# A state-space block with experts on one core: the decay buffer is laid out in another order

### What does this kernel compute?

```python
h = _layernorm(x) * (1 + ca) + sa
xs = silu(conv(h @ in_proj_w.T ...)); z = ...
A = -exp(clip(A_log, -5.0, 2.0))                      # (D, N) = (128, 32)
Bm = xs @ B_w.T + B_b; Cm = xs @ C_w.T + C_b          # (.., N)
dt = clip(softplus(xs @ dt_w.T + dt_b), 0.001, 0.2)   # (.., D)

def step(state, inp):                                 # state (32, D, N), 256 steps
    x_t, dt_t, B_t, C_t = inp
    A_bar = exp(dt_t[:, :, None] * A[None])
    B_bar = dt_t[:, :, None] * B_t[:, None, :]
    state = clip(state * A_bar + B_bar * x_t[:, :, None], -10.0, 10.0)
    y = einsum('bn,bdn->bd', C_t, state)
    return state, y

x = x + ga * layernorm((y * silu(z)) @ out_w.T + out_b + h) ...
h = _layernorm(x) * (1 + cb) + sb
y = _gelu(xt @ W1) @ W2 + sum_e cw[:, e] * (_gelu(xt @ Wu[e]) @ Wd[e])
x = x + gb * y
```

### What was edited?

The buffer `decay` held, for each partition, step, sequence and state, in that order (N = 32 innermost). It now holds half chunk, sequence within a group of four (i, BQ = 4), state (n), step within the half (t, HT = 8), group (g, BG = 8). One exponential now writes four rows of 64 adjacent elements and reads `dt` in steps of four elements, where it wrote single elements 32 apart and read adjacent ones. A turn of one step and group loads 128 weight columns that lie 64 elements apart, where they were adjacent.

```diff
-        decay = sb("decay", [P, T, NB, N])
+        decay = sb("decay", [P, 2, BQ, N, HT, BG])
...
                 for n in range(n0, n1):
-                    nc.scalar.activation(decay[:, half * HT:(half + 1) * HT, :, n],
-                                         dt[:, half * HT * NB:(half + 1) * HT * NB].rearrange("p (t b) -> p t b", b=NB),
+                    nc.scalar.activation(decay[:, half, :, n, :, :],
+                                         dt[:, half * HT * NB:(half + 1) * HT * NB]
+                                         .rearrange("p (t g i) -> p i t g", g=BG, i=BQ),
                                          ACT.Exp, scale=neg_a[:, n:n + 1]).then_inc(decay_made[half], 1)
...
                 for g in range(BG):
                     last = nc.tensor.transpose(decay_ps[:, g, :],
-                                               decay[:, k, g * BQ:(g + 1) * BQ, :].rearrange("p b n -> p (b n)"), ident[:, :])
+                                               decay[:, k // HT, :, :, k % HT, g].rearrange("p i n -> p (i n)"), ident[:, :])
                 last.then_inc(decay_turned, 1)
```

### What did one profiled run look like?

How to read it: one execution, slowest core, us unless ns; L and a number is a source line. 1 busy time by engine, 2 the same in 40 slices (tenths; PEclk the granted TensorE clock), 3 DMA queues, 4 the chain that set the end, 5 groups by cost and what they waited for, 6 DMA issues and landing times.

```text
span 1766.7 us, 36156 instructions
## 1 busy us (share of the span) xinstructions
PE 1350.4 (76%) x12308; PEld 998.8 (57%) x12308; DVE 1441.5 (82%) x2360; ACT 1235.6 (70%) x2659; POOL 842.3 (48%) x619
## 2 busy tenths in 40 slices
PE   2466578787877878788787877778777887878887
PEld 0355466556565665556565555555656565666665
DVE  2478888988988887989989898988988899898932
ACT  2877667688777768867776887777687677777332
POOL 4523324536555353655535365553636555461543
PEclk9877669999999988999999999999998899999999
DMA  2000000000000000000000000000000000000000
GB/s 88 13 1 8 7 7 1 13 7 8 13 6 12 0 12 6 6 12 6 12 0 12 6 6 12 6 12 0 12 6 6 12 6 6 1 10 4 7 7 13
DMA packets 31359, 17.01 MB, mean 10 GB/s; under 512 B 4929, under 2 KB 30913, under 8 KB 31041
## 3 DMA queue, kind: packets, MB, share of 16 engines
q1 hardware_dynamic: 30000, 15.57, 3.4%
q10 hardware_dynamic: 1296, 0.63, 0.1%
HBM read 11.99 MB, written 4.19 MB: 9 GB/s over the span
## 4 chain that ended last, share of the span: by engine, by line
PE 32%; DVE 27%; ACT 18%; issue 16%; DVEq 3%; POOL 2%; ACTq 1%; DMA 0%; POOLq 0%
ACT decay L543 12%; DVE prod L757 9%; PE up_ps L1061 7%; DVE prod L748 7%; PE decay_ps L948 7%; PE work L1048 6%; PE y_ps L982 3%; PE input_ps L963 3%; ACT scaled_in L569 3%; DVE state L762 3%; DVE scaled_in L742 2%; DVEq L717 2%; DVE o L724 1%; ACT L531 1%; DVE bn L716 1%
## 5 line engine op out<-in xcount | busy, mean ns | idle before, releaser
L543 ACT ACTIVATE decay<-dt,neg_a 128x256 f32<-128x256 f32 x1024 | 551.6, 729 | 0.4
L948 PE MATMUL decay_ps<-ident,decay 128*128 128x128 f32 x2048 | 311.9, 301 | 307.3 <-DVE prod L748 262.0
L498 POOL TENSOR_TENSOR acc<-acc,scaled 128x512 f32<-128x512 f32 x128 | 239.1, 1868 | 512.2 <-DVE scaled L777 511.8
L569 ACT ACTIVATE scaled_in<-input_ps,b_q 128x128 f32<-128x128 f32 x1024 | 290.5, 372 | 258.2 <-PE input_ps L963 220.3
L948 PEld LDWEIGHTS decay_ps<-ident,decay 128*128 128x128 f32 x2048 | 249.5, 154 | 388.5 <-DVE prod L748 328.4
L757 DVE TENSOR_TENSOR prod<-scaled_in,prod 128x1024 f32<-128x1024 f32 x256 | 344.5, 1346 | 36.0 <-ACT scaled_in L569 27.2
L762 DVE TENSOR_SCALAR state<-prod 128x1024 f32<-128x1024 f32 x256 | 315.1, 1231 | 9.8
L1048 PEld LDWEIGHTS work<-wd_sb,hid 128*128 128x128 f32 x2304 | 283.1, 197 | 69.8 <-issue 55.0
L748 DVE TENSOR_TENSOR prod<-decay_ps,state 128x1024 f32<-128x1024 f32 x256 | 310.4, 1212 | 0.0
L1048 PE MATMUL work<-wd_sb,hid 128*128 128x128 f32 x2304 | 295.1, 283 | 16.2 <-ACT h_t L579 12.3
L1061 PE MATMUL up_ps<-h_t,wu_sb 128*128 128x512 f32 x576 | 300.9, 649 | 8.1 <-ACT hid L554 8.1
(11 more groups left out here) (126 smaller groups left out, 1288.7 us busy)
## 6 DMA issues: line engine op xcount, KB each, us to landing
x_in<-in_x SPq DMA_DIRECT2D x64, 64.0 KB, 1.9
x_res<-in_x SPq DMA_DIRECT2D x64, 64.0 KB, 1.9
out_y<-acc SPq DMA_DIRECT2D x64, 64.0 KB, 1.7
wu_sb<-in_wu SPq DMA_DIRECT2D x1, 1152.0 KB, 7.5
wd_sb<-in_wd SPq DMA_DIRECT2D x1, 1152.0 KB, 9.8
hid<-in_wmod ACTq DMA_DIRECT2D x1, 384.0 KB, 5.1
x_in<-in_x SPq DMA_DIRECT2D x16, 16.0 KB, 1.8
in_w_sb<-in_in_w SPq DMA_DIRECT2D x1, 128.0 KB, 2.3
```

Source lines behind the costliest of these rows:

```text
L498: nc.gpsimd.tensor_tensor(acc[:, :, :], acc[:, :, :], scaled[:, e % 2, :].rearrange("p (j d) -> p j d", j=NT), ALU.add).then_inc(acc_step, 1)
L543: nc.scalar.activation(decay[:, half * HT:(half + 1) * HT, :, n], dt[:, half * HT * NB:(half + 1) * HT * NB].rearrange("p (t b) -> p t b", ...
L569: last = nc.scalar.activation(scaled_in[:, k % 2, g, :], input_ps[:, g, :], ACT.Copy, scale=b_q[:, q % 2, k * BG + g:k * BG + g + 1])
L948: last = nc.tensor.transpose(decay_ps[:, g, :], decay[:, k, g * BQ:(g + 1) * BQ, :].rearrange("p b n -> p (b n)"), ident[:, :])
```

### How long did it take before?

| | before |
|---|---|
| time, median of 3 | 1777.52 us |
| profiled execution: time, span | 1768.53 us, 1766.7 us |
| busy, whole span: TensorE, weight load, VectorE, ScalarE, GpSimd | 1350.4, 998.8, 1441.5, 1235.6, 842.3 us |
| busy in one steady chunk (930 to 1035 us): same order | 82.5, 61.3, 92.7, 78.2, 54.9 us |
| granted TensorE clock, whole span; that chunk | 0.917; 0.95 |
| chain that ended last: TensorE, VectorE, ScalarE, issue | 32%, 27%, 18%, 16% |
| its line with the largest share | the decay exponentials, 12% |

### Faster or slower?

New time over old: 1.0809, so slower.

| | before | after |
|---|---|---|
| time, median | 1782.05 us (1771.12 to 1789.39, 4 runs) | 1925.16 us (1924.10 to 1926.69, 4 runs) |
| ratio, 95% interval | | 1.0809 (1.0746 to 1.0872) |
| span of the profiled execution | 1766.7 us | 1924.9 us |
| busy: TensorE, weight load, VectorE, ScalarE, GpSimd | 1350.4, 998.8, 1441.5, 1235.6, 842.3 us | 1479.9, 1103.8, 1417.1, 1385.2, 811.8 us |
| granted TensorE clock | 0.917 | 0.887 |

What follows compares the result with a forecast made beforehand. The prediction took VectorE and TensorE to set the pace together, with ScalarE mostly off the path. From 1777 us it added 85 for slower weight loads and took off 55 for ScalarE's gain: 1807 us, range 1700 to 1885.

Steps and rivals of the forecast that it cites:

- the prediction's sum: Whole kernel, likeliest case: slower weight loads with some of ScalarE's gain, 1777 + 85 - 55 = 1807 us.
- The bound: Steady chunk of about 105 us: VectorE (93) and TensorE (82) set the pace together, ScalarE (78) is third.
- ScalarE's term: Exponentials on ScalarE: up to 290 ns less each, 297 us of ScalarE in all; 55 us saved in the sum.
- the worst case: Exponentials on ScalarE: no gain from the new layout, kernel at 1860 us.
- the best case: Exponentials on ScalarE fall to about 440 ns: if all came true, 60 to 70 us saved, 1710 us.
- an even chance: ScalarE's gain, doubted because the input is read 16 bytes apart, with no ScalarE measurement for that.
- TensorE's term: Decay weight loads at 0.6 ns a column: a step's eight turns 1.09 to about 1.7 us, 160 in all, 85 reaching the end.
- nine steps with expert products: About nine of 16 steps: TensorE's wait for VectorE doesn't absorb load growth; about 5.7 us a chunk, 85 in all.

### Why was the prediction wrong: the direction came true, but not its reason, the engine or the size?

**Main cause.** Each exponential reads `dt` 16 bytes apart, and that slows ScalarE from 539 to 680 ns of busy time for one, 144.8 us over the 1024. With that read made adjacent and all else as in the changed kernel, the time is 1755.62 us, 1.4% under the kernel before (ratio 0.9857, 0.9815 to 0.9900); with the read step put alone into the kernel before, it is 1900.76 us (ratio 1.0684). The prediction said 1807 us, 1700 to 1885, and slower with a chance of 0.51; 1925.16 us lies 40 us above the range. That it came out slower is luck in part: the prediction's sum was above the old time only by the slower weight loads, and those alone cost 4 us.

**The bound.** It took VectorE (93 us of a chunk of 105) and TensorE (82) for the pace and ScalarE (78) for third, off the path for the most part. As shares of a chunk that is right, but the exponentials are packed into runs, in which ScalarE has no gap, and behind them in its queue stand the scaled inputs and the gelus. In one chunk ScalarE's busy time grew by 9 us (77.2 to 86.2) and the chunk by 9.5. The exponentials' share of the chain that ended last rose from 12% to 30%, and VectorE's wait for scaled inputs from 27.2 to 101.5 us.

**ScalarE's term, the step that failed.** It was put at -55 us in the sum, a gain, with zero as the worst case, and 1860 us for that. Measured, it is a loss of 142 us: with the loads 64 elements apart in both, the old exponentials give 1783.26 us and the new ones 1925.16 (with adjacent loads in both it is 95, 1778.93 to 1874.37). The price came from the mean, 729 ns against an estimate of about 440 for adjacent data. Two things were wrong. The mean has overlap in it; by pace, rows of 64 with adjacent reading gain 122 ns (539 to 417), not 290, and that gain is worth 28 us of time (1783.26 to 1755.62 with the same slow loads). The prediction's 60 to 70 us for the best case rested on waits for the decays of 45 and 24 us, of the products and of their weight loads; those overlap, and are 46 us together. And the trace had a product whose moving data are read 16 bytes apart, at 403 ns against 309; the prediction used it for TensorE. For ScalarE it gave the gain an even chance, and no gain was the worst that it priced, never a cost above the old one. Reading 16 bytes apart is dearer on ScalarE (680 ns) than writing 128 bytes apart (539), and with both scattered the pace is that of the reading alone (675), so the gain of adjacent writes is not seen at all.

The Trainium skill, "SBUF — State Buffer", in its note on cachelines (section "Door 1: The DMA port swizzle") says that SBUF has lines of 16 bytes, and that at least two accesses to a line are needed to absorb the memory's latency. The runs agree: in steps of 8 bytes an exponential takes 443 ns, in steps of 16 and 32 bytes 680 and 681. The same note lets float32 step by four elements for free; here that step pays in full, and the measurement decides. That the lines are the cause is not isolated: in the two slow reads the address also goes back three times within an exponential, in the two fast ones never.

**TensorE's term.** The prediction had the turns (in each step eight weight loads of decays, each with its product) grow by 160 us in all, and 85 of those reach the end. The mechanism is right, the size off. (Its 5.7 us a chunk also make 91 us over 16 chunks, not 85.) Loads of 128 columns 256 bytes apart rose from a median of 141 to 255 ns, 0.9 ns a column more where 0.6 was assumed. But they overlap with the products: the eight turns take 1.45 us where they are not held up (1.09 before), and 1.7 was forecast. The turns' busy time rose by 86 us, not by 160. The 85 us of it that were to reach the end were 4: with the slow loads alone put into the kernel before, the time is 1783.26 us (ratio 1.0028, 0.9998 to 1.0058). TensorE's wait for VectorE ahead of the loads shrank by 55 us and took most of the rest up. The assumption that nine steps with expert products have no such room fell.

**Together.** The two parts don't add up. The new exponentials with adjacent loads took 1874.37 us (ratio 1.0533), so the slow loads are worth 51 us beside them and 4 alone. A likely reason is a ring of ScalarE and TensorE once ScalarE leads: the decays end, TensorE turns them and makes the inputs, and ScalarE scales those before its next exponentials. ScalarE's wait for the inputs is 188.8 us with adjacent loads and 260.6 with loads apart. But with the old exponentials it rose nearly as much, from 220.3 to 273.9 us, and cost almost nothing, so the wait alone doesn't prove the ring. Why the loads count here and not there is not shown.

**The clock.** In the profiled executions TensorE's granted clock fell from 0.917 to 0.887. By the one measure on record, the slower clock is a small part of the loss. The old kernel itself was measured 13 times at clocks from 0.876 (1787.42 us) to 0.916 (1768.45 us), 19 us for 0.04; by that rate the fall of 0.03 is worth about 14 us of the 143, an estimate that holds the changed kernel to the old one's rate. Products that the change doesn't touch moved unequally: the experts' first product from 300.9 to 323.5 us in all, the inputs' from 178.7 to 189.1, the experts' second from 295.1 to 294.0. The clock was 0.879 to 0.896 over the four runs with the new exponentials and adjacent loads, and 0.896 to 0.928 over the ten with the slow loads alone. That range overlaps the old kernel's own, so what moves the clock is not shown.

### What carries over to other kernels?

When a layout is turned around, price the reading side and the writing side of each engine apart: in these exponentials float32 read in steps of 16 or 32 bytes (2.7 ns an element, busy time over count over 256) was slower than scattered writes (2.1) and hid all that adjacent writes gave (1.6 with adjacent reading). Take an instruction's pace from busy time over count, or from a row of several in the timeline, not from its mean, and look for the stretches in which an engine has no gap before calling it off the path. An operation that got dearer in front of an idle wait can cost next to nothing (the slow loads alone: 4 us), and count in company with another change (51 us beside the slow exponentials). So test parts of a change together as well as alone.

### What did the runs show of the hardware that was not expected?

- ScalarE, exponentials of 256 float32 elements on 128 partitions, busy time of one: reading adjacent and writing rows of 64, 417 ns; reading 8 bytes apart, 443; 16 bytes, 680; 32 bytes, 681. Writing 128 bytes apart and reading adjacent, 539; reading 16 bytes apart and writing scattered (512 bytes apart), 675.
- A weight load of 128 float32 columns: median 141 ns adjacent and 255 ns at 256 bytes apart.
